# Splitting the shared expert's weights during the gate stage, with the normalized rows in a ring of four blocks

**Trace summary.** One profiled execution on the slowest core, in us unless ns is written; L12 is line 12 of the kernel. 1 busy time (PEld: TensorE's weight loads), 2 busy tenths in 40 slices (PEclk: granted clock), 3 DMA queues, 4 the chain that ended last, 5 costly groups with the idle time before them and its releaser, 6 DMA issues. The chain is left out here.

```text
span 2169.9 us, 29955 instructions
## 1 busy us (share of the span) xinstructions
PE 1618.8 (75%) x9728; PEld 1357.0 (63%) x9728; DVE 1538.5 (71%) x3007; ACT 994.3 (46%) x1677; POOL 471.9 (22%) x355
## 2 busy tenths in 40 slices
PE   0037775535579878999999999729995689875786
PEld 0023444534467768999999999714553578764665
DVE  8935888554468775677777776548997577767787
ACT  0017775213234433444444444328884554443554
POOL 0200000004710002333333333200000322312553
PEclk9987887557789988999999999959997799997998
DMA  4230000114777878354525244230000000000001
GB/s 138 97 110 0 0 1 0 63 32 103 139 228 277 257 278 307 64 145 123 162 48 147 43 142 135 44 98 0 0 0 32 13 1 0 0 25 16 20 19 39
DMA packets 102261, 181.57 MB, mean 84 GB/s; under 512 B 27184, under 2 KB 81200, under 8 KB 97536
## 3 DMA queue, kind: packets, MB, share of 16 engines
q1 hardware_dynamic: 85120, 159.59, 23.0%
q0 software_dynamic: 17024, 20.53, 5.6%
HBM read 267.31 MB, written 70.14 MB: 156 GB/s over the span
## 5 line engine op out<-in xcount | busy, mean ns | idle before, releaser
L110 PE MATMUL p_r<-xs_hi,w_r 128*128 128x256 f32 x1248 | 355.5, 285 | 1.4 <-DVE xs_lo L1568 1.4
L112 PE MATMUL p_r<-xs_hi,w_r 128*128 128x256 f32 x1248 | 352.0, 282 | 0.0
L111 PE MATMUL p_r<-xs_lo,w_r 128*128 128x256 f32 x1248 | 352.0, 282 | 0.0
L110 PEld LDWEIGHTS p_r<-xs_hi,w_r 128*128 128x128 f32 x1248 | 235.8, 189 | 1.8 <-DVE xs_lo L1568 1.8
L111 PEld LDWEIGHTS p_r<-xs_lo,w_r 128*128 128x128 f32 x1248 | 236.0, 189 | 0.0
L112 PEld LDWEIGHTS p_r<-xs_hi,w_r 128*128 128x128 f32 x1248 | 235.9, 189 | 0.0
L1446 POOL DMA_INDIRECT h_acc<-y_out,slot_token x78 | 127.5, 1634 | 357.4 <-ACT y_out L1530 292.5
L1542 ACT ACTIVATE lin_r<-p_r,b 128x256 f32<-128x256 f32 x312 | 129.9, 467 | 148.4 <-issue 128.4
L1797 PE MATMUL p_j<-xa,wm_f 128*128 128x512 f32 (+1 forms) x384 | 167.6, 594 | 0.9 <-ACT gate L1881 0.9
L110 PE MATMUL p_s<-x_hi,w_hi_s 128*128 (+1 forms) x256 | 107.7, 421 | 68.7 <-PEq L1201 44.8
L1595 DVE SCALAR_TENSOR_TENSOR g_r<-p_r,b,lin_r 128x256 f32<-128x256 f32 x156 | 68.3, 479 | 108.4 <-ACT lin_r L1542 108.4
(11 more groups left out here) (387 smaller groups left out, 4789.5 us busy)
## 6 DMA issues: line engine op xcount, KB each, us to landing
w_r<-w_split SPq DMA_DIRECT2D x78, 2048.0 KB
w_r<-w_split SPq DMA_DIRECT2D x39, 1024.0 KB
w_split<-chunk SPq DMA_DIRECT2D x32, 1024.0 KB, 6.0
chunk<-in_w SPq DMA_DIRECT2D x32, 512.0 KB, 3.8
w_split<-chunk SPq DMA_DIRECT2D x32, 256.0 KB, 6.3
b<-in_b_out SPq DMA_DIRECT2D x39, 128.0 KB, 2.1
h<-in_x SPq DMA_DIRECT2D x4, 1024.0 KB, 5.9
h_rows<-h SPq DMA_DIRECT2D x4, 1024.0 KB, 3.9
```

What stands on the lines that cost most here:

```text
L110: pe.matmul(out, w_hi, m_hi, start=(first and k == 0), stop=False)
L111: pe.matmul(out, w_hi, m_lo, start=False, stop=False)
L112: mm = pe.matmul(out, w_lo, m_hi, start=False, stop=(last and k == n - 1))
```

**Starting point.**

| | us |
|---|---|
| time, median of 3 runs | 2174.25 |
| lowest and highest | 2173.09, 2174.4 |
| time of the profiled execution | 2171.72 |
| its span | 2169.9 |
| busy in the span: TensorE matrix products | 1618.8 |
| busy: VectorE | 1538.5 |
| busy: ScalarE | 994.3 |
| busy: GpSimd | 471.9 |
| TensorE busy from 482 to 515 (33 us) | 2.12 |
| VectorE busy from 482 to 515 | 6.13 |
| ScalarE busy from 482 to 515 | 5.28 |

**Computes.**

```python
h = h + _L0_ffn_ref(_layernorm(h, axis=-1), ...)

def _L0_ffn_ref(x, gate_w, gate_b, w1, b1, w3, b3, w2, b2, sw1, sb1, sw3, sb3, sw2, sb2):
    ...
    D, I, E = (256, 512, 8)
    ...
    scores = jax.nn.softmax(xt @ gate_w.T, axis=-1)
    biased = scores + gate_b
    _, idx = jax.lax.top_k(biased, TOPK)
    ...
    shared = swiglu((xt @ sw1 + sb1) * (xt @ sw3 + sb3)) @ sw2 + sb2
    return (routed + shared).reshape(b, s, d)
```

**Modification.** The shared expert's weight buffers and biases move into a class of their own that is created before the gate stage and lives through both stages. The gate stage loads the parts into two raw buffers, ScalarE makes the high term of a part after a block's copies, and VectorE the low term after a block's scores. The buffer of normalized rows shrinks from eight blocks to a ring of four, and VectorE waits for a block's store before it writes over it. The loops of SyncE, ScalarE and VectorE in the gate stage are unrolled. The shared stage loses its first block of code.

```diff
+class SharedWeights:
+    def __init__(self, nc, ctx):
...
+        self.w13_hi = sb("w13_hi_s", [P, NJ, KT, 4 * P], F32R)
+        self.w13_lo = sb("w13_lo_s", [P, NJ, KT, 4 * P], F32R)
+        self.w2_hi = sb("w2_hi_s", [P, NJ, D], F32R)
+        self.w2_lo = sb("w2_lo_s", [P, NJ, D], F32R)
+        self.b13 = sb("b13_s", [P, 4 * NJ])
+        self.b2 = sb("b2_s", [P, 1, D])
+    def parts(self, a):
+        for j in range(NJ):
+            yield (self.w13_hi[:, j].rearrange("p k c -> p (k c)"), self.w13_lo[:, j].rearrange("p k c -> p (k c)"),
+                   a["w13"][(E * NJ + j) * P:(E * NJ + j + 1) * P, :])
+        yield self.w2_hi[:].rearrange("p j d -> p (j d)"), self.w2_lo[:].rearrange("p j d -> p (j d)"), a["w2"][E * P:(E + 1) * P, :]

-def gate_stage(chip, a, route, xn, xn_rows):
+def gate_stage(chip, a, route, shared, xn_rows):
...
+        XR = 4
+        parts = list(shared.parts(a))
+        xn = sb("xn_rows", [P, XR, BT, D])
+        raw = sb("raw_s", [P, 2, KT * 4 * P])
...
             def _(sp):
...
-                with sp.Fori(0, NB, 1) as i:
+                def load_part(k):
+                    if k >= 2:
+                        sp.wait_ge(s_wlo, k - 1)
+                    sp.dma_start(raw[:, k % 2], parts[k][2]).then_inc(s_raw[k % 2], 16)
+                load_part(0)
+                load_part(1)
+                sp.dma_start(shared.b13[:, :], a["b13"][E * P:(E + 1) * P, :]).then_inc(s_bias, 16)
+                sp.dma_start(shared.b2[:, 0], a["b_out"][E * P:(E + 1) * P, :]).then_inc(s_bias, 16)
+                for i in range(NB):
                     sp.wait_ge(s_xn, BT * (i + 1))
-                    sp.dma_start(xn_rows[ds(i * BLK, BLK), :].rearrange("(t p) d -> p t d", p=P), xn[:, ds(BT * i, BT)]).then_inc(s_keep, 16)
-                sp.wait_ge(s_keep, 16 * NB)
+                    sp.dma_start(xn_rows[i * BLK:(i + 1) * BLK, :].rearrange("(t p) d -> p t d", p=P), xn[:, i % XR]).then_inc(s_keep[i % XR], 16)
+                    if 2 <= i < len(parts):
+                        load_part(i)
+                for r in range(XR):
+                    sp.wait_ge(s_keep[r], 16 * (NB // XR))
+                sp.wait_ge(s_bias, 32)
...
             def _(act):
...
-                with act.Fori(1, NB // 2, 1) as n:
-                    rows(2 * n, 0)
-                    rows(2 * n + 1, 1)
+                def part_high(k):
+                    act.wait_ge(s_raw[k % 2], 16 * (k // 2 + 1))
+                    act.activation(parts[k][0], raw[:, k % 2], ACT.Copy).then_inc(s_whi, 1)
+                for i in range(NB):
+                    rows(i, i % 2, i < 2)
+                    if 1 <= i <= len(parts):
+                        part_high(i - 1)
...
             def _(dve):
...
                 def rows(i, first=False):
                     if not first:
                         dve.wait_ge(s_tr, KT * i)
+                    if i >= XR:
+                        dve.wait_ge(s_keep[i % XR], 16 * (i // XR))
...
-                with dve.Fori(0, NB - 2, 1) as i:
+                def part_low(k):
+                    dve.wait_ge(s_whi, k + 1)
+                    dve.tensor_tensor(parts[k][1], raw[:, k % 2], parts[k][0].bitcast(F32), ALU.subtract).then_inc(s_wlo, 1)
+                for i in range(NB - 2):
                     rows_low(i + 1)
                     rows(i + 2)
                     scores(i)
+                    if i < len(parts):
+                        part_low(i)
...
-def shared_expert_stage(chip, a, route, scratch):
+def shared_expert_stage(chip, a, route, shared, scratch):
...
-        with nc.sbuf_tensor("raw_s", [P, KT * 4 * P], F32) as raw, nc.Block() as block:
...
-                    sp.dma_start(raw[:, :], src).then_inc(s_ld, 16)
...
-                    act.activation(hi, raw[:, :], ACT.Copy).then_inc(s_hi, 1)
...
-                    dve.tensor_tensor(lo, raw[:, :], hi.bitcast(F32), ALU.subtract).then_inc(s.c13 if j < NJ else s.c2, 1)
```

More of the change, by code:

```diff
@@ L800, in __init__, with sb @@
         self.fresh = sb("block_fresh", [1, NRB], I32)
-def gate_stage(chip, a, route, xn, xn_rows):
+class SharedWeights:
+    def __init__(self, nc, ctx):
+        def sb(name, shape, dt=F32):
+            return ctx.enter_context(nc.sbuf_tensor(name, shape, dt))
+        self.w13_hi = sb("w13_hi_s", [P, NJ, KT, 4 * P], F32R)
[10 more added lines that the diff above has]
+def gate_stage(chip, a, route, shared, xn_rows):
     nc = chip.nc
@@ L853, in gate_stage @@
         s_xn = sem("g_xn_ready")
-        s_keep = sem("g_xn_kept")
+        s_keep = [sem(f"g_xn_kept{r}") for r in range(XR)]
+        s_raw = [sem(f"shared_part_loaded{r}") for r in range(2)]
+        s_whi = sem("shared_part_hi")
+        s_wlo = sem("shared_part_lo")
+        s_bias = sem("shared_biases_loaded")
         s_xa = sem("g_later_set")
@@ L893, in transposes @@
                         for t in range(BT):
-                            mm = pe.transpose(p_t[kt][:, t * P:(t + 1) * P], xn[:, BT * i + t, kt * P:(kt + 1) * P], chip.ident[:, :])
+                            mm = pe.transpose(p_t[kt][:, t * P:(t + 1) * P], xn[:, i % XR, t, kt * P:(kt + 1) * P], chip.ident[:, :])
                         mm.then_inc(s_tr, 1)
@@ L930, in rows @@
                         act.activation(x_full[:, parity, kt], p_t[kt][:, :], ACT.Copy).then_inc(s_xf, 1)
-                rows(0, 0, first=True)
-                rows(1, 1, first=True)
-                with act.Fori(1, NB // 2, 1) as n:
-                    rows(2 * n, 0)
-                    rows(2 * n + 1, 1)
+                def part_high(k):
[5 more added lines that the diff above has]
+                        part_high(i - 1)
                 act.wait_ge(s_mx, 1)
@@ L955, in rows @@
                         dve.wait_ge(s_tr, KT * i)
+                    if i >= XR:
+                        dve.wait_ge(s_keep[i % XR], 16 * (i // XR))
                     for t in range(BT):
-                        dve.tensor_scalar(xn[:, ds(BT * i + t, 1)], chip.h[:, ds(BT * i + t, 1)], chip.mv[:, ds(BT * i + t, 1), 0], rstd[:, ds(BT * i + t, 1)],
+                        dve.tensor_scalar(xn[:, i % XR, t:t + 1], chip.h[:, ds(BT * i + t, 1)], chip.mv[:, ds(BT * i + t, 1), 0], rstd[:, ds(BT * i + t, 1)],
                                           ALU.subtract, ALU.mult).then_inc(s_xn, 1)
@@ L1043, with __init__ @@
 class ExpertBuffers:
-    def __init__(self, nc, ctx, tag):
+    def __init__(self, nc, ctx, tag, weights):
         def sb(name, shape, dt=F32):
@@ L1051, in ps @@
             return ctx.enter_context(nc.psum_tensor(name + tag, shape, F32))
[L1053 to L1056, removed]
+        self.w13_hi, self.w13_lo, self.w2_hi, self.w2_lo = weights.w13_hi, weights.w13_lo, weights.w2_hi, weights.w2_lo
         self.lin = sb("lin", [P, 2, BLK])
@@ L1184, in shared_expert_stage @@
         sem = stage_semaphores(nc, ctx)
-        u = ExpertBuffers(nc, ctx, "_s")
+        u = ExpertBuffers(nc, ctx, "_s", shared)
         s = ExpertSems(sem, "_s")
-        b13 = ctx.enter_context(nc.sbuf_tensor("b13_s", [P, 4 * NJ], F32))
-        b2 = ctx.enter_context(nc.sbuf_tensor("b2_s", [P, 1, D], F32))
+        b13, b2 = shared.b13, shared.b2
         s_b2 = sem("shared_bias_added")
-        s_ld = sem("shared_loaded")
-        s_hi = sem("shared_hi_ready")
         s_sent = sem("slots_listed")
@@ L2643, in build_program @@
         attention_stage(chip, a, scratch)
[L2644 to L2647, removed]
+        with nc.sbuf_tensor("x_hi", [P, KT, B, XS], F32R) as chip.x_hi, nc.sbuf_tensor("x_lo", [P, KT, B, XS], F32R) as chip.x_lo, \
+                ExitStack() as inner:
+            shared = SharedWeights(nc, inner)
+            gate_stage(chip, a, route, shared, scratch["xn"])
+            shared_expert_stage(chip, a, route, shared, scratch)
         routed_experts_stage(chip, a, route, scratch)
```

**Predicted.** The prediction took the serial load-and-split stretch before the shared expert's products to lie wholly on the path: 2174.25 - 33.0 gained + 1.0 for load waits and unrolled code = 2142 us, range 2135 to 2150.

**After the run.** Run time went down by 1.7%.

| | before | after |
|---|---|---|
| median, us | 2173.67 (4 runs, 2169.74 to 2174.4) | 2136.64 (4 runs, 2134.2 to 2139.66) |
| ratio, 95% interval | | 0.9834, 0.9817 to 0.9851 |
| span of the profiled execution | 2169.9 | 2137.9 |

The ratio's interval is a gain of 32.4 to 39.8 us of 2173.67. The profiled execution of the changed kernel (2139.66) is the slowest of its four, which is why the two spans differ by 32.0 only.

The account below looks back on a forecast made before the run.

Parts of the forecast that it names:

- The gain of the stretch: Between gate stage and the shared expert's first product: taking out five serial load-and-split rounds gains 33.0 of 34.5 us.
- a border between the stages: After the gate stage: about 1.2 to the biases' issue and 0.3 from last split to first product stay, 1.5 us together.
- the waits of the gate loop: Five of eight gate blocks: 1.06 of copy fits ScalarE's 3.45 idle, 1.23 of subtraction fits VectorE's 2.48.
- the 1.0 allowed for waits for loads and for unrolled code: Gate loop: loads sharing the queue with stored rows may wait a little, and unrolled code may cost; 1.0 us added.
- the start of the sum: Whole kernel before the change: 2174.25 us, from which the forecast subtracts its gain and adds its cost.
- a few us of the kind: Stages behind the change: TensorE's clock may fall otherwise, by a few us.
- The feared way to a slower kernel: Gate loop: loads and stores delay each other, parts stay at 5.9; 44 added against 33 saved, 2185 us; slower 0.02.
- the waits of 3.6 for the ring: Gate loop, within the slower case: the four blocks that reuse the ring of normalized rows wait some 3.6 us each.

**Why the prediction was right, and what it mis-sized.**

The main cause is the stretch between the gate stage and the shared expert's products, in which one load, one copy and one subtraction followed each other five times while TensorE and GpSimd did nothing (0.00 busy in 34.46). With the work moved into the gate stage, the time from the last gate instruction to the first product fell from 34.65 to 1.31, which is 33.3 us. With that stretch put back into the changed kernel, so that the parts were loaded and split twice, the time was 2167.4 against a median of 2170.97 in 19 runs of the kernel before: all but 3.6 of the gain was gone. With the stretch only shortened, by 13.25, through a second raw buffer in the kernel before, the kernel was 11.7 us faster.

The forecast was 2142 (2135 to 2150); the measured time is 2136.64.

- The gain of the stretch was put at 33.0, with 1.5 left for a border between the stages. The traces show 33.3, with 1.31 left. Right in kind and size; 0.2 of the missing 0.3 is a slip of the sum, which counted the stretch from the end of VectorE's last gate instruction (0.19 long) and the border from its start.
- The work was said to fit into the waits of the gate loop: 1.06 of copy into 3.45 of ScalarE's idle time, 1.23 of subtraction into 2.48 of VectorE's. It did. The changed kernel's copies and subtractions wait for nothing, and the engines' waits shrank by 5.5 and 6.6, for 5.4 and 6.1 of added work; 0.7 and 0.9 of that came with unrolling alone. The Trainium skill, in "DMA: Bandwidth & Descriptors", section "Rules for kernel authors", advises to issue a load early, compute, and wait for it late; the trace agrees: the first two loads are issued from 400.75 on, and the first copy starts at 410.50 and has waited for none of them.
- The term that was mis-sized is the 1.0 allowed for waits for loads and for unrolled code. The gate stage got 0.8 shorter, not 1.0 longer: 78.1 to 77.3. Unrolling alone gave 77.4, and unrolling with all five parts in the loop 77.3, so the parts cost nothing that can be read, and the loops' own overhead was what went: 5.52 to 5.35 a block. The prediction had taken unrolled code for a cost. All three loops were unrolled together. That VectorE's is the one that mattered is read from the kernel before: inside its loop VectorE's first subtraction of a block started 0.18 after the end of the ScalarE copy that it waits for, in the last block, whose code stands behind the loop, 0.04, and with unrolled loops 0.03; that is 0.15 of the 0.17. No run unrolled that loop by itself. The Trainium skill's "Advanced Engine Details and Errata", section "Control Flow Timing", gives some 51 ns for a branch and 108 ns for a compare and branch; an estimate from that page, one of each a pass, is 0.16. No row here shows a branch, and the 0.15 stands behind a wait of 2.48 and not at the end of a pass, so that the estimate comes near 0.17 doesn't show the branches to be the cause.
- The rest of the distance to 2142, some 3 us (5.4 less 1.8 and 0.3), no run ties to the change. The traces give 33.3 + 0.8 = 34.1 for the stages that the diff touches, which lies within the interval of 32.4 to 39.8. Most of the rest may lie in the start of the sum: it began at 2174.25, the median of three runs, while 19 other runs of the same kernel have a median of 2170.97, and 2170.97 - 34.1 = 2136.9 is close to the measured 2136.64. That is a fit and not a test. The profiles can't settle it: from the shared expert's first product to the end, where the diff adds or removes no instruction, six profiled executions (before, after, and four kernels that differ only in the stages ahead) took 1657.0 to 1660.4, and the changed kernel's is the longest of them, which is the wrong way. Of its 3.4 over the kernel before, 3.0 is one fall of the granted clock in the time mix stage; whether that is chance or comes with the change isn't shown. The prediction had allowed for a few us of the kind, without a direction.
- The feared way to a slower kernel, loads and stores that delay each other in one queue until every part stands in the loop at 5.9, wasn't near, nor were the waits of 3.6 for the ring: the changed kernel's list of waits has none for a part's load and none of VectorE for a store. Even with the gate loop's second raw buffer taken away, where rounds were some 5.9 and ScalarE waited 9.2 for loads, the gate stage grew by 0.8 only and the kernel took 2135.55. The second buffer is thus a margin and not the reason for the gain.

What isn't settled: the kernel with the parts split twice had a median 2.3 below that with unrolled loops alone, while their profiled spans are equal (2167.1); whether something small beyond stretch and loop is in it, such as the ring or the buffers' new places, stays open.

**What to carry to other kernels.**

Look between stages for stretches in which TensorE is idle and every busy time is small (here 2.12, 6.13 and 5.28 in 33 us): work there that depends on no result of the stage before can go into that stage, and its price is read from the idle time before each instruction of the host loop, per engine and per pass. Where a side chain's round is a little longer than a pass of its host, compare the excess times the number of rounds with the idle time first; a few rounds may never reach the path. Two buffers where the work stood gave some 12 of the 34 us, by overlapping loads alone.

**What the runs showed of the hardware that was not expected.**

- The loops that the program ran as loops on SyncE, ScalarE and VectorE cost 0.17 us a pass in a stage whose engines wait for one another: unrolled, with everything else equal, a pass took 5.35 instead of 5.52. Of that, 0.15 lies between the end of a ScalarE copy and the start of the VectorE subtraction that waits for it: 0.18 inside the loop, 0.04 behind it in the same kernel.
- The same 16 matrix products of the time mix stage took 7.11 in the profiles of two kernels and 8.80 to 10.13 in those of four others, after equal pauses of 1.85 and 0.9: in the kernel before the granted clock was 1.00, in the changed one it fell to 0.66 and 0.77 (means over 6 us, between the levels of 2.4 and 1.2 GHz). The Trainium skill's "TensorE: Matmul & The Clock Gate", Part 1, says that the moment at which the clock rises varies from run to run of the same kernel. Each trace here is of another kernel, so none shows that; four runs of the changed kernel took 2134.2 to 2139.66, the longest at the lowest mean granted clock (0.902, against 0.904 to 0.906). A difference of 3 us between two profiles of this kernel may thus lie in the clock, and is to be looked for stage by stage.
- A shorter pause before the shared expert's products (11.45 instead of 44.81) didn't go with another clock at their start: 0.52 over the first 3.42 us before, 0.51 over the first 3.38 after, then 1.00 in both. The pause doesn't fix that time, though: with the gate loop's second raw buffer taken away the pause was 11.44, and the clock was 0.50 over the first 6 us.
